# Moving the x1 transposes from step 6 to step 5 of a batch, and the cast of the normalized x behind the sigmoid

**Trace summary.** One profiled execution on the slowest core, in us unless ns is written; L12 is line 12 of the kernel. 1 busy time (PEld: TensorE's weight loads), 2 busy tenths in 40 slices (PEclk: granted clock), 3 DMA queues, 4 the chain that ended last, 5 costly groups with the idle time before them and its releaser, 6 DMA issues.

```text
span 1729.0 us, 34127 instructions
## 1 busy us (share of the span) xinstructions
PE 1697.4 (98%) x12442; PEld 1498.7 (87%) x12442; DVE 690.2 (40%) x1171; ACT 776.6 (45%) x1007; POOL 210.3 (12%) x303
## 2 busy tenths in 40 slices
PE   6999999999999999999999999899999999999999
PEld 6888888888888888888888888799999999999998
DVE  5323323323324224233133132455555464655553
ACT  5545545446445455455454454433333333334332
POOL 1111212112111112122121121000000000000000
PEclk9999999999999999999999999999999999999999
DMA  8767767676777677677676676545262535435351
GB/s 262 217 185 218 209 193 204 202 206 204 190 211 211 187 210 215 183 210 211 193 219 193 197 207 198 155 153 175 95 221 98 196 119 174 141 127 176 101 181 58
DMA packets 199674, 315.75 MB, mean 183 GB/s; under 512 B 25368, under 2 KB 152672, under 8 KB 199520
## 3 DMA queue, kind: packets, MB, share of 16 engines
q1 hardware_dynamic: 176176, 236.05, 48.3%
q0 software_dynamic: 23344, 77.68, 12.8%
HBM read 235.06 MB, written 78.58 MB: 181 GB/s over the span
## 4 chain that ended last, share of the span: by engine, by line
PE 91%; DMA 4%; ACT 2%; DVE 1%; issue 1%; SPq 1%; POOLq 0%; ACTq 0%; DVEq 0%
PE fill_ps L539 37%; PE scores_ps L704 18%; PE fill_ps L685 13%; PE scores_ps L571 9%; PE heads_ps L585 8%; PE heads_ps L685 5%; ACT probs L742 2%; DMA k_scr<-k_stage 1%; DMA ctx_raw<-ctxT_in 1%; PE fill_ps L644 0%; SPq L312 0%; DMA xnT<-stat_scr 0%; DMA q_scr<-q_stage 0%; DMA probs<-WKT_in 0%; PE scores_ps L539 0%
## 5 line engine op out<-in xcount | busy, mean ns | idle before, releaser
L742 ACT ACTIVATE probs<-scores_ps 125x1792 f32<-125x1792 f32 x192 | 320.1, 1667 | 110.0 <-PE heads_ps L585 66.2
L539 PE MATMUL fill_ps<-ctx_hl,wK 128*128 128x250 f32 x2304 | 310.6, 284 | 9.3 <-DVE wK L901 8.4
L704 PE MATMUL scores_ps<-ctx_hl,wK 128*128 128x448 f32 x1536 | 316.7, 362 | 0.4 <-ACT st_row L771 0.4
L539 PEld LDWEIGHTS fill_ps<-ctx_hl,wK 128*128 128x128 f32 x2304 | 284.5, 191 | 32.1 <-issue 28.8
L704 PEld LDWEIGHTS scores_ps<-ctx_hl,wK 128*128 128x128 f32 x1536 | 288.0, 188 | 20.5 <-issue 0.8
L539 PE MATMUL fill_ps<-wV,ctx_hl 128*125 128x512 f32 x1152 | 286.8, 398 | 0.0
L539 PEld LDWEIGHTS fill_ps<-wV,ctx_hl 128*125 128x125 f32 x1152 | 208.9, 186 | 49.9
L685 PE MATMUL fill_ps<-wQ,wV 128*128 128x448 f32 x1152 | 243.0, 365 | 0.0
L498 POOL DMA_DIRECT2D k_scr<-k_stage x192 | 139.4, 726 | 769.5 <-DVE k_stage L982 714.9
L685 PEld LDWEIGHTS fill_ps<-wQ,wV 128*128 128x128 f32 x1152 | 216.0, 188 | 16.9
L571 PE MATMUL scores_ps<-q_st,k_st 96*125 96x224 f32 x1536 | 203.5, 275 | 14.4 <-ACT probs L742 9.3
(11 more groups left out here) (82 smaller groups left out, 1328.3 us busy)
## 6 DMA issues: line engine op xcount, KB each, us to landing
k_st<-k_scr SPq DMA_DIRECT2D x576, 125.0 KB, 3.1
v_sb<-w_in SPq DMA_DIRECT2D x96, 512.0 KB, 4.6
k_scr<-k_stage POOLq DMA_DIRECT2D x192, 250.0 KB, 3.8
ctx_raw<-ctxT_in SPq DMA_DIRECT2D x48, 500.0 KB, 5.4
q_st<-q_scr SPq DMA_DIRECT2D x192, 112.0 KB, 3.1
k_stage<-w_in SPq DMA_DIRECT2D x32, 512.0 KB, 3.6
q_scr<-q_stage POOLq DMA_DIRECT2D x64, 224.0 KB, 3.9
x_ln<-x_in SPq DMA_DIRECT2D x16, 448.0 KB, 4.7
```

Of the source, the lines that this page charges most:

```text
L539: last = pe.matmul(out_, lhsT(kt, a), rhs(kt, c), start=(kt == 0 and t == 0), stop=(kt == KT - 1 and t == 2))
L704: last = pe.matmul(y_ps[:, dt, 0:T], w2[:, slot, a, k, dt * P:(dt + 1) * P], hid_hl[:, slot, d, k, :], start=(c == 0 and k == 0 and t == 0 ...
L742: nc.scalar.activation(probs[0:ST, s % 3], scores_ps[0:ST, :, 0:2 * L], ACT.Sigmoid, scale=SCALE).then_inc(s_probs, 1)
```

**Timings so far.**

| what | before |
|---|---|
| median of 3 runs | 1730.21 us |
| profiled execution, its own time | 1730.66 us |
| its span | 1729.0 us |
| TensorE matmuls busy | 1697.4 us (98%) |
| ACT busy | 776.6 us (45%) |
| DVE busy | 690.2 us (40%) |
| granted TensorE clock, of full speed | 0.998 |
| one sigmoid on ACT, mean | 1.667 us, 192 times |
| cast of the normalized transposed x on ACT, median | 0.944 us, 15 times |
| copy of one half of x1T on ACT, median | 0.535 us |
| copy of one K projection on ACT, mean | 0.362 us, 192 times |

**Task.**

```python
q = (layernorm(x) @ Wq.T).reshape(B, L, H, D) * scale
k = (ctx @ Wk.T).reshape(B, -1, H, D)
v = (ctx @ Wv.T).reshape(B, -1, H, D)
scores = sigmoid(einsum('blhd,bshd->bhls', q, k))
o = einsum('bhls,bshd->blhd', scores, v).reshape(B, L, E)
x1 = x + tanh(g_xattn) * (o @ Wo.T)
tokens = layernorm(x1).reshape(8, 448, 512)
h = gelu(einsum('etd,edf->etf', tokens, w1) + b1[:, None, :])
out = x1 + tanh(g_ffn) * (einsum('etf,efd->etd', h, w2) + b2[:, None, :])
```

**Change tried.** The two transposes U of a batch's predecessor go from step 6 (behind K6) to step 5 (behind K5) in the list of fills. All engines take their order from that list. As a bank is the place in the list modulo 3, K6 goes from bank 0 to 2, U0 from 1 to 0 and U1 from 2 to 1; the others keep theirs. ACT's cast of the normalized transposed x stands in step 5 directly behind the sigmoid, no longer behind that step's fills. Batch 0 has no U, and the last batch has its own places for them.

```diff
     FILL = [...
-            (3, "K", 3), (4, "K", 4), (4, "Q", 3), (5, "K", 5), (6, "K", 6), (6, "U", 0),
-            (6, "U", 1), (7, "K", 7), (7, "Q", 0), (7, "V", 0), (7, "S", 0), (8, "K", 8), (8, "V", 1), (9, "K", 9),
+            (3, "K", 3), (4, "K", 4), (4, "Q", 3), (5, "K", 5), (5, "U", 0),
+            (5, "U", 1), (6, "K", 6), (7, "K", 7), (7, "Q", 0), (7, "V", 0), (7, "S", 0), (8, "K", 8), (8, "V", 1), (9, "K", 9),
...
                     if s > 0 and s % 3 == 0 and attends(b):
                         o_hi(b, s // 3 - 1)
+                    if s == 5 and attends(b) and prepares(b):
+                        act.wait_ge(s_x_norm, b + 1)
+
+                        act.wait_ge(full["Q"], KT * (b + 1))
+                        nc.scalar.copy(xnT[:, HI], x_t[:]).then_inc(s_x_hi, 1)
                     for kind, i in fills_at(b, s):
...
                         ctx_hi(b + 1, nh, npar, CTX_SPLITS[s])
-                    if s == 5 and attends(b) and prepares(b):
-                        act.wait_ge(s_x_norm, b + 1)
-
-                        act.wait_ge(full["Q"], KT * (b + 1))
-                        nc.scalar.copy(xnT[:, HI], x_t[:]).then_inc(s_x_hi, 1)
```

**Predicted.** TensorE, busy 98% of the span, was taken to bound the attention stage. Giving back 0.70 us and paying 0.10 nets 0.60 us per batch, about 8.4 us over 14 batches; forecast 1722.5 us, range 1718 to 1728.

**Effect.** New time over old: 0.9963, so close to no change.

The changed kernel takes 1722.96 us, the median of 20 runs (1717.62 to 1728.41), against 1729.01 us for the kernel before in 20 runs (1724.19 to 1733.91): 6.05 us less, a ratio of 0.9963 with a 95% interval of 0.9952 to 0.9974. Of 1729 us that interval is a gain of 4.5 to 8.3 us. The profiled execution took 1722.54 us, with a span of 1720.9 us where it was 1729.0 us; both traces have 34127 instructions.

A forecast was written before the change was run, and what follows sets the result against it.

The forecast's parts named there:

- sum of 8.4 us: Whole kernel: net 0.60 us per batch in the 14 batches whose transposes move, about 8.4 us, all on the path setting the end.
- The wait and its price: TensorE, steps 5 and 6: transposes fill the sigmoid wait behind K5; step 6 gives back 0.70 us, step 5 pays 0.10.
- The sum for a batch: TensorE, each of batches 1 to 14: 0.70 us given back in step 6 less 0.10 paid in step 5, net 0.60 us.
- ACT doesn't take it back: ACT, steps 5 and 6: cast ends as before, sigmoid of step 6 starts about 0.5 us later, still before TensorE wants it.
- K5's copy: ACT, behind the cast of x: takes 0.37 us and comes 1.5 us later, but its keys are read at step 9.
- the subtraction of x: DVE: it and the moments move by about 1 us, with several to spare.
- The way to the slower side: Step 6 sigmoid and next scores, K5's keys or x late by 1 us in 15 batches: about 1737 us; slower by over 0.5%: 0.07.

**Why the prediction was right, and where its sum was off.**

The forecast was 1722.5 us with a range of 1718 to 1728, more likely within 0.5% than faster by more; measured were 1722.96 us against 1729.01 us, a ratio of 0.9963 (0.9952 to 0.9974). That the times agree within 0.5 us is partly luck. The forecast started from 1730.21 us, the median of 3 runs; its sum of 8.4 us would give 1721.8 us, and the 0.7 us up to 1722.5 have no reason given. The median of 20 runs of the kernel before is 1.2 us lower than the start, and the kernel gained 6.05 us, not 8.4.

**The cause.** The kernel is faster because TensorE, which sets the time of the attention stage, no longer stands still for the sigmoid of step 5 in every batch: the eight transposes of x1, work that it does anyway, fill that wait. With the transposes moved alone, the cast left in its old place, the ratio was the same 0.9963 (0.9944 to 0.9983). With the cast moved alone it was 1.001 (0.9995 to 1.0025). With the transposes moved to step 4, ahead of the wait, it was 1.0009 (0.9997 to 1.0022), and the wait of 0.43 us stayed. With half of them in step 5 it was 0.9982 (0.9966 to 0.9997). The order of the PSUM banks changes with the list. In the kernel with the transposes in step 4 the projection K6 has the same new bank as in the changed kernel, without a gain; the banks of the other fills were not tested by themselves.

**The wait and its price: right.** The prediction had step 6 give back 0.70 us and step 5 pay 0.10 us for the longer filling. Measured from start to start it is 0.71 and 0.11 us. The wait's listed idle time of 0.44 us understates it: K5 to the next scores took 2.00 us with the wait, and the changed kernel goes on from K5 after 1.40 us (596.49 to 597.89), so 0.60 us were lost. Reading how far the modelled ends overlap elsewhere, rather than counting 0.44 us, found that.

**The sum for a batch: too small by 0.09 us.** It was 0.60 us and is 0.69 us. The missing part is mostly the 0.08 us from the scores of step 7 to K7. Scores that directly follow the transposes are listed with 1.11 us, and so were the scores of step 6 behind the wait; others have 1.03. There used to be two slow ones in a batch, and now there is one. Why they are slower isn't shown. For 14 batches that is 9.7 us instead of the forecast 8.4.

**From batches to the whole kernel: not forecast, and partly open.** Of the 9.7 us that regular batches give, the medians show 6.05 us (4.5 to 8.3). Two errors of the forecast stand against each other: the batch gained more than forecast, and the kernel less than its batches. In the profiled pair the stretch from the first to the last cast of x shortened by 9.6 us and the span by 8.1 us: 1.0 us was lost ahead of that stretch and 0.5 us behind it. In the last batch one wait for a transfer of q grew from 2.9 to 4.1 us. It was 3.0 us with the transposes moved alone and 2.8 us with half of them moved, but with the cast moved alone it wasn't there at all, and with the transposes in step 4 it was 1.8 us. The kernel before had also paid delays that have nothing to do with the change, as the last part shows: its 14 batches took 943.2 us, and those of the kernel with the cast moved alone, of the same regular length, 940.8 us. Whether more than 1 or 2 us of the gain is truly given back, in the last batch or where the loop over batches restarts, was not isolated: both ends of a single execution vary by as much as the sum in question. The first cast starts at 64.1 us with the cast moved alone and at 65.5 us with half of the transposes moved, and from the last cast to the end it is 718.1 us in the former and 722.0 us in the changed kernel.

**ACT doesn't take it back: right, with its sizes too large.** The sigmoid of step 6 was to start 0.5 us later, because ACT would be busy until then with the cast, K5's copy and the copies of x1T. The cast ends where it did, 3.26 us behind the start of K5 (3.27 before), as forecast. The sigmoid starts only 0.14 us later against the start of K5 (4.27 us where it was 4.13), and it ends 1.1 us before the scores of step 7 start. The forecast added up listed durations, 2.37 us for the cast and the three copies, but ACT's starts follow each other more closely: from the start of the cast to that of the sigmoid it is 1.95 us (598.81 to 600.76). In the kernel with the cast left behind the fills it is ACT that waits, 0.37 us for the heads, and the sigmoid starts at 4.26 us all the same. So the heads, themselves 0.11 us later behind the transposes, allow no earlier start, and ACT's queue costs nothing beyond that. On DVE the subtraction of x was to move by about 1 us; it starts 0.6 us later, 3.89 us behind the start of K5 where it was 3.30.

**The way to the slower side** was that this sigmoid, the keys of K5 or the low part of x come late, for 1737 us. It didn't happen: TensorE's waits for sigmoids between 130 and 1070 us fell from 6.8 to 0.5 us, and no wait for keys stands in that stretch. K5's store leaves 4.59 us behind the start of K5 (596.49 to 601.08) where it left after 3.19 us, 1.4 us later, where 1.5 was forecast for K5's copy. Its keys are read at step 9.

**What to carry to other kernels.**

On an engine that bounds a stage, look for the one wait that comes back in every round, and move into it independent work that this engine does elsewhere in the round. What it is worth is read from start to start against the same pair of operations without the wait (0.60 us here, with 0.44 us listed), and what a filler hides is bounded by the wait: 0.70 us of transposes closed the wait of 0.60 us and paid 0.11 us in that step, while 0.35 us of them paid 0.02 us. The batches gained 0.69 and 0.41 us. Then check with the waits of the helping engines, as here the sigmoid with 1.1 us to spare, that the filler's own clean-up doesn't open the next wait.

**What the runs showed that was not expected.**

The expert stage, which no edit touches, shows two tempos in the six traces. These are the matmuls of its first product, line 685 of the changed kernel (ns: lowest, median, highest; first and last start in us):

```profile
L685 PE MATMUL heads_ps<-wQ,wV x384: 362/365/369, 1104.4 to 1707.8; 128*128 128x448 f32 x192
```

and of the kernel with the transposes moved alone:

```profile
L685 PE MATMUL heads_ps<-wQ,wV x384: 362/368/369, 1101.5 to 1710.3; 128*128 128x448 f32 x192
```

3 ns per matmul, at a granted clock of 1.00 from 1120 us on in both. From the first to the last start of the second product (line 704) it is 604.3 us in the one and 609.7 us in the other, a difference nearly as large as the change under study. The other four traces have 604.3 us. The slow tempo stands in one trace only, so whether it belongs to the execution or to that kernel isn't shown, and why it comes is open. If it belongs to the execution, it is one reason why runs of one kernel lie up to 10 us apart.

Another source of scatter is the transfer of the context. In the kernel before, one batch (247 to 315 us) took 67.76 instead of 67.21 us. The chain of waits there shows where most of it went (start us, us):

```profile
278.13 6.69 DMA ctx_raw<-ctxT_in
...
285.78 1.67 ACT probs L742
...
287.59 1.11 PE scores_ps L571 x8
```

The page's median time to landing for this transfer is 5.4 us; this one took 6.69 us. ACT's cast of the context stands ahead of a sigmoid in its queue and passed the delay on to it, and so to the scores: from the K projection ahead of them to their start it is 1.99 us (285.60 to 287.59), where the next batch has 1.52 us (353.36 to 354.88). Regular batches show what a change does in a round, and what it does to the whole time needs many runs.
